# Scores of head pairs alternate row halves over four PSUM banks, with one bank each for the transposes and the attend result

## What was changed

The scores of a pair are now issued together: the two row halves alternate, and the four results of two pairs lie in four banks. The transposes and the attend result are left with one bank each in self-attention (the second names, which cross-attention and feed-forward use, point to two of the four scores banks). The transposes of a head move ahead of the scores of a later pair, the attend goes behind the odd head, and VectorE takes maxima two heads ahead and copies the transposes of one head back, behind the reciprocal. The pieces of cross-attention go into a function `beside(h)` and keep their head numbers.

```diff
-        bS, bT, bO = ([bank(f"{n}{i}") for i in range(2)] for n in "STO")
+        bS = [bank(f"S{i}") for i in range(4)]
+        bT, bO = [bank("T0"), bS[2]], [bank("O0"), bS[3]]
...
-            def scores(h):
-                b, p2, lo = h // HEADS, h % HEADS // 2, h % 2 * DH
-                if h >= 2:
-                    pe.wait_ge(exp_done, h - 1)
-                if h % HEADS == 0:
+            def scores(J):
+                b, p2 = J // PAIRS, J % PAIRS
+                if J == 1:
+                    pe.wait_ge(ln_done, 1)
+                if J >= 2:
+                    pe.wait_ge(exp_done, 2 * J - 2)
+                if p2 == 0:
                     pe.wait_ge(q_evac, b * 4 + 4)
                     pe.wait_ge(kv_evac, b * 8 + 8)
                 for t in range(QT):
-                    last = nc.tensor.matmul(bS[h % 2][:, t * S:(t + 1) * S], q[lo:lo + DH, b % 2, p2, t * P:(t + 1) * P],
-                                            k[lo:lo + DH, b % 2, p2, :], start=True, stop=True)
-                last.then_inc(s_done, 1)
+                    for e in range(2):
+                        lo = e * DH
+                        last = nc.tensor.matmul(bS[(2 * J + e) % 4][:, t * S:(t + 1) * S],
+                                                q[lo:lo + DH, b % 2, p2, t * P:(t + 1) * P],
+                                                k[lo:lo + DH, b % 2, p2, :], start=True, stop=True)
+                        if t == QT - 1:
+                            last.then_inc(s_done, 1)
 
             def transposes(h):
-                if h >= 2:
-                    pe.wait_ge(t_evac, h - 1)
+                if h >= 1:
+                    pe.wait_ge(t_evac, h)
                 pe.wait_ge(norm_done, h + 1)
...
             def attend(J):
-                if J >= 2:
-                    pe.wait_ge(o_evac, J - 1)
+                if J >= 1:
+                    pe.wait_ge(o_evac, J)
                 pe.wait_ge(t_evac, 2 * J + 2)
...
             scores(0)
             scores(1)
-            for h in range(NH2):
-                if h < NQKV:
-                    project(1, h)
-                if h + 2 < NH2:
-                    scores(h + 2)
-                if h >= 4 and h % 2 == 0:
-                    attend(h // 2 - 2)
-                if h >= 1:
-                    transposes(h - 1)
-                (pieces of cross-attention at their h)
-            attend(NJ - 2)
-            transposes(NH2 - 1)
+            for J in range(NJ):
+                if J < NQKV // 2:
+                    project(1, 2 * J)
+                transposes(2 * J)
+                beside(2 * J)
+                if J + 2 < NJ:
+                    scores(J + 2)
+                if J < NQKV // 2:
+                    project(1, 2 * J + 1)
+                transposes(2 * J + 1)
+                if J >= 1:
+                    attend(J - 1)
+                beside(2 * J + 1)
...
             maximum(0)
+            maximum(1)
             for h in range(NH2):
-                if h + 1 < NH2:
-                    maximum(h + 1)
+                if h + 2 < NH2:
+                    maximum(h + 2)
+                inverse(h)
+                if h >= 1:
+                    probs_out(h - 1)
                 if 4 <= h < NQKV:
                     kv_out(1, h - 4)
-                if h >= 2:
-                    probs_out(h - 2)
-                inverse(h)
```

More of the change, by code:

```diff
@@ L834, in transposes @@
                     for t in range(QT):
-                        last = nc.tensor.transpose(bT[h % 2][:, kt * S + t * P:kt * S + (t + 1) * P],
+                        last = nc.tensor.transpose(bT[0][:, kt * S + t * P:kt * S + (t + 1) * P],
                                                    pr[:, h % RINGP, t, kt * P:(kt + 1) * P], eye[:])
@@ L846, in attend @@
                         h = 2 * p2 + e
-                        last = nc.tensor.matmul(bO[J % 2][e * DH:(e + 1) * DH, 0:S], v[:, b % 2, kt, h * DH:(h + 1) * DH],
+                        last = nc.tensor.matmul(bO[0][e * DH:(e + 1) * DH, 0:S], v[:, b % 2, kt, h * DH:(h + 1) * DH],
                                                 prT[:, h % RINGP, kt, :], start=(kt == 0), stop=(kt == QT - 1))
@@ L976, in _, with beside @@
                     variance(0, 1)
-            scores(0)
-            scores(1)
-            for h in range(NH2):
-                if h < NQKV:
-                    project(1, h)
-                if h + 2 < NH2:
-                    scores(h + 2)
-                if h >= 4 and h % 2 == 0:
-                    attend(h // 2 - 2)
-                if h >= 1:
-                    transposes(h - 1)
+            def beside(h):
                 if h == HEADS:
@@ L1011, in _ @@
                     context_g(1)
-            attend(NJ - 2)
-            transposes(NH2 - 1)
+            scores(0)
+            scores(1)
+            for J in range(NJ):
[11 more added lines that the diff above has]
+                beside(2 * J + 1)
             cscores(0)
@@ L1089, in probabilities @@
                 for t in range(QT):
-                    last = nc.scalar.activation(pr[:, h % RINGP, t, :], bS[h % 2][:, t * S:(t + 1) * S], ACT.Exp,
+                    last = nc.scalar.activation(pr[:, h % RINGP, t, :], bS[h % 4][:, t * S:(t + 1) * S], ACT.Exp,
                                                 bias=nmax[:, h % HEADS, t:t + 1],
@@ L1096, in heads_out @@
                 act.wait_ge(av_done, J + 1)
-                nc.scalar.activation(oT[:, J // PAIRS % 2, J % PAIRS, :], bO[J % 2][:, 0:S], ACT.Copy).then_inc(o_evac, 1)
+                nc.scalar.activation(oT[:, J // PAIRS % 2, J % PAIRS, :], bO[0][:, 0:S], ACT.Copy).then_inc(o_evac, 1)
             def keys_out(part):
@@ L1222, in maximum @@
                 dve.wait_ge(s_done, h + 1)
-                nc.vector.tensor_reduce(nmax[:, h % HEADS, :], bS[h % 2][:].rearrange("p (t s) -> p t s", s=S), axis=AX.X,
+                nc.vector.tensor_reduce(nmax[:, h % HEADS, :], bS[h % 4][:].rearrange("p (t s) -> p t s", s=S), axis=AX.X,
                                         op=ALU.max, negate=True).then_inc(max_done, 1)
@@ L1234, in probs_out @@
                     dve.wait_ge(av_done, h // 2 - 1)
-                nc.vector.tensor_copy(prT[:, h % RINGP].rearrange("p a s -> p (a s)"), bT[h % 2][:]).then_inc(t_evac, 1)
+                nc.vector.tensor_copy(prT[:, h % RINGP].rearrange("p a s -> p (a s)"), bT[0][:]).then_inc(t_evac, 1)
             def residual(b, done, count, bias, added):
@@ L1307, in _ @@
                     scale_shift(1, 0)
-            probs_out(NH2 - 2)
             probs_out(NH2 - 1)
```

## The computation

```python
q = (xq @ Wq).reshape(B, N, HEADS, D_HEAD)      # N = 256, HEADS = 16, D_HEAD = 64
k = (xc @ Wk).reshape(B, S, HEADS, D_HEAD)      # self-attention: xc = xq = layer norm of x
v = (xc @ Wv).reshape(B, S, HEADS, D_HEAD)
scores = jnp.einsum('bnhd,bshd->bhns', q, k) * D_HEAD ** (-0.5)
attn = jax.nn.softmax(scores, axis=-1)
out = jnp.einsum('bhns,bshd->bnhd', attn, v).reshape(B, N, HEADS * D_HEAD)
return out @ Wo + bo
```

## The kernel as it stood

| what | value |
|---|---|
| median of three runs | 537.52 us |
| the profiled execution | 536.65 us |
| its span (slowest core, core 1) | 534.9 us |
| spans of the eight cores | 529.2 to 534.9 us |
| granted TensorE clock, mean of core 1 and of core 0 | 0.949 and 0.964 |
| first and last scores matmul | 388.9 and 476.3 us |
| TensorE busy, 417 to 429 us (second half of the first sequence) | 12.00 of 12.00 us |
| VectorE, ScalarE, GpSimd busy in the same stretch | 8.40, 4.67, 4.82 us |
| TensorE busy, 440 to 450 us, at granted clock 0.66 | 10.00 of 10.00 us |
| TensorE busy, 450 to 460 us, at granted clock 1.00 | 10.00 of 10.00 us |
| one reciprocal of VectorE in the head loop | 156 ns |

### One profiled run, no edit

One profiled execution on the slowest core, in us unless ns is written; L12 is line 12 of the kernel. 1 busy time (PEld: TensorE's weight loads), 2 busy tenths in 40 slices (PEclk: granted clock), 3 DMA queues, 4 the chain that ended last, 5 costly groups with the idle time before them and its releaser, 6 DMA issues. The chain is left out here.

```text
span 534.9 us, 5934 instructions; the slowest of 8 cores (529.2 to 534.9 us)
## 1 busy us (share of the span) xinstructions
PE 444.0 (83%) x2062; PEld 288.5 (54%) x2062; DVE 407.6 (76%) x426; ACT 306.7 (57%) x648; POOL 259.9 (49%) x184
## 2 busy tenths in 40 slices
PE   2749789988699899698998897386989989999887
PEld 1426455555465455355565565264656557665565
DVE  1029799998979999989899999997446654567644
ACT  4487368568368668657857858620354443363434
POOL 0115367757647757656666656655033332342120
PEclk9958799999799999989999999989999997999989
DMA  7920000000000000000000000000500000000000
GB/s 183 313 77 2 0 0 2 0 1 1 0 2 0 1 0 2 0 1 1 0 1 0 0 1 1 1 1 0 197 0 1 0 2 0 1 1 0 1 1 21
DMA packets 5542, 10.93 MB, mean 20 GB/s; under 512 B 900, under 2 KB 3176, under 8 KB 5416
## 3 DMA queue, kind: packets, MB, share of 16 engines
q1 hardware_dynamic: 5512, 10.54, 6.4%
HBM read 10.28 MB, written 0.26 MB: 20 GB/s over the span
## 5 line engine op out<-in xcount | busy, mean ns | idle before, releaser
L190 POOL TENSOR_TENSOR hs<-hs,Cb 128x960 f32<-128x960 f32 (+1 forms) x96 | 182.4, 1904 | 122.7 <-DVE hs L401 122.7
L401 DVE TENSOR_TENSOR_SCAN hs<-dA,psB 128x960 f32<-128x960 f32 x96 | 184.9, 1926 | 2.1
L549 PE MATMUL psY<-hs,eye 128*128 128x320 f32 (+1 forms) x512 | 150.3, 432 | 5.9 <-POOL hs L190 5.9
L305 ACT ACTIVATE dA<-dt,A 128x319 f32<-128x319 f32 x256 | 120.5, 548 | 5.8 <-DVE hs L401 5.7
L549 PEld LDWEIGHTS psY<-hs,eye 128*128 128x128 f32 x512 | 95.6, 196 | 40.6 <-POOL hs L190 9.1
L391 DVE TENSOR_TENSOR psB<-psB,dtu 128x960 f32<-128x960 f32 x96 | 99.0, 1031 | 20.4 <-PE psB L520 20.2
L520 PE MATMUL psB<-part,sel 96*128 96x320 bf16 (+2 forms) x336 | 54.2, 281 | 43.9 <-DVE hs L401 41.1
L520 PEld LDWEIGHTS psB<-part,sel 96*128 96x128 bf16 x336 | 30.5, 101 | 76.5 <-DVE hs L401 59.4
L754 POOL TENSOR_TENSOR pr<-pr,rinv 128x512 f32<-128x512 f32 x32 | 33.5, 1047 | 72.4 <-DVE rinv L1229 72.4
L291 ACT ACTIVATE Cb<-psP 128x960 f32<-128x960 f32 (+3 forms) x48 | 40.4, 841 | 22.5 <-PE psP L520 22.5
L1090 ACT ACTIVATE pr<-at_S,nmax 128x256 f32<-128x256 f32 x64 | 29.7, 473 | 26.4 <-DVE nmax L1223 26.4
(11 more groups left out here) (160 smaller groups left out, 531.3 us busy)
## 6 DMA issues: line engine op xcount, KB each, us to landing
cw<-in_cw SPq DMA_DIRECT2D x4, 512.0 KB, 9.0
ip<-in_ip SPq DMA_DIRECT2D x4, 256.0 KB, 8.0
wq<-in_wq SPq DMA_DIRECT2D x2, 512.0 KB, 8.4
wo<-in_wo SPq DMA_DIRECT2D x2, 512.0 KB, 11.3
sel<-in_sel SPq DMA_DIRECT2D x1, 768.0 KB, 7.4
Wop<-in_op SPq DMA_DIRECT2D x4, 128.0 KB
wk<-in_wk SPq DMA_DIRECT2D x1, 512.0 KB, 9.8
wv<-in_wv SPq DMA_DIRECT2D x1, 512.0 KB, 10.9
```

The lines of the kernel that those rows point to most:

```text
L190: nc.gpsimd.tensor_tensor(hs[:, (U * NP + i) % HRING, 0:n, t0:], hs[:, (U * NP + i) % HRING, 0:n, t0:], Cb[:, U % 2, n0:n0 + n, t0:], ALU. ...
L305: last = nc.scalar.activation(dA[:, i % RING, m, 1:T], dt[:, U % 2, h, 1:T], ACT.Exp, scale=A[:, a:a + 1])
L401: nc.vector.tensor_tensor_scan(hs[:, (U * NP + i) % HRING, 0:n].rearrange("p n t -> p (n t)"), dA[:, i % RING, 0:n].rearrange("p n t -> p ...
L549: last = nc.tensor.matmul(psY[h][:, t0:T], eye[:], hs[:, (U * NP + i) % HRING, m, t0:], start=(n0 + m == 0), stop=(n0 + m == NS - 1))
```

## A guess before measuring

TensorE was taken to bound the head loop. Pairs gain 14 us (six at 1.0, ten at about 0.8), waits return 1 us: net about 13 us, so 524.5 us, range 519.5 to 530.

## Measured

The kernel now needs 0.65% more time.

The changed kernel took 540.98 us (median of 11 runs), the kernel before 537.52 us in the runs beside it. The ratio of the undisturbed runs is 1.0065, with a 95% interval of 1.004 to 1.0091: slower by about 3.5 us, where 13 us less had been forecast.

A forecast was written before the change was run, and what follows sets the result against it.

The forecast's parts named there:

- two row halves side by side take half the time: Head loop scores: a pair's eight instructions take about 1.1 us instead of 2.12, at most 16 us over 16 pairs.
- the ring through one transpose bank: Pairs without projections: reciprocal, GpSimd, transposes, copy, maximum loop over two heads, 3.2 us before hand-overs, estimated 3.5 with them.
- the forecast gain: Head loop: six pairs with projections gain 1.0 us each, the ten others about 0.8 us, 14 us in all.
- the sum: Whole kernel: 14 us gained over 16 pairs, 1 us given back in waits, net about 13 us.
- waits at the cross-attention pieces: At the start, the cross-attention pieces and the last two transposes, waits should cost 1 us more than now.
- The other side of the forecast: Head loop: transposes wait for the previous copy, pauses lower the clock; pair 4.5 us, kernel about 540; slower 0.04.
- Its second half: Head loop: TensorE's pauses bring stretches of lower clock, like the one at clock 0.66.

## Afterwards

### Why the prediction was wrong

The forecast was 524.5 us (13 us less); the kernel took 540.98 us, 0.65% more than before.

**The main cause.** The change does take about 17 us of scores off TensorE, and the waits that its new order makes, with the lower clock that followed them, cost more than that. TensorE now issues the scores two heads at a time, and it reaches the transposes of an odd head and the pieces of cross-attention later against the scores: the mean of the layer norm stood behind the transposes of head 22 and the scores of head 25, and now stands behind the transposes of head 23 and the scores of head 27. VectorE takes each maximum a head earlier against the reciprocals. So the programs of VectorE and ScalarE have results that TensorE needs next standing behind work that TensorE has only just issued or not reached. Two edits that only move such work, and leave banks and matmuls as the change made them, brought the kernel from 540.98 to 522.41 us: VectorE's reciprocal ahead of the maximum gave 5.9 us, ScalarE's pieces of cross-attention one head later gave 13.0 us (of which up to 2.3 us may be no cost of the change, since the scores waited that long for an exponential before it too).

**Right: two row halves side by side take half the time.** The eight scores instructions of a pair were put at about 1.1 us from a neighbouring matmul group that uses both halves; they take 1.06 us, and the scores' busy time fell from 35.6 to 18.8 us. That this is time on the path was shown where TensorE bounds the loop: with both edits in place, putting transposes between the two halves raised the time from 522.41 us to 534.49 and 535.00 us and a pair from 3.25 to 4.30 us. The page "TensorE: Matmul & The Clock Gate" of the Trainium skill says, in "Packing small matmuls — row/col tiling", that small matmuls on different tiles of the array run concurrently; the trace agrees, with eight in the 1.06 us that four took.

**Half right: the ring through one transpose bank.** A pair of heads without projections was to take 3.5 us, and one with projections to gain a full 1.0 us. The prediction saw that VectorE's strict order closes a loop of about 3.5 us and led it through the copy of the transposes: reciprocal, multiply, transposes, copy, maximum. The chain of the changed kernel shows another one, of 3.75 us: transposes, scores, the maximum of those very scores, the reciprocal behind it, multiply, transposes. VectorE asks for the maximum of a head whose scores were issued just before, and the reciprocal that TensorE's next transposes need stands behind it although its exponential had been done for 1.3 us. Giving odd heads of the first sequence a second transpose bank changed nothing (540.82 us); exchanging reciprocal and maximum brought the pair to 3.29 us, and then a copy of the transposes does end most of what is left of TensorE's waits (4.5 of 5.7 us ahead of the transposes on core 0, with both edits). In the pairs with projections the ring also goes through a projection and its copy, and took 5.4 us, against the 5.0 that the forecast gain leaves of 6.0; the exchange brought 5.06 us. Up to head 22, core 0 gained 4.9 us where the sum has 6 x 1.0 + 5 x 0.8 = 10.

**Wrong, and the step that turned the sign: that waits at the cross-attention pieces (with those at the start and at the last two transposes) cost only 1 us more than now.** No row stood behind that price. Between the transposes of head 22 and the first scores of cross-attention the changed kernel needs 29.9 us on one core where it took 20.6, a loss of 9.2 us, where the sum has a gain of 5 x 0.8 - 1 = 3 us. By an estimate from the durations of the same work at either clock, about 6 us of the 9.2 are waits and about 3 the lower clock behind them. ScalarE has the square, the deviation and the two copies of the context product in front of the exponential of an odd head. ScalarE waited at such a piece before the change too (idle for 2.05 us ahead of the square), but TensorE had other work meanwhile and did not stand still. Now ScalarE is idle for 3.53 us there, and the exponential behind the piece is held up, though its scores are ready, until TensorE has nothing left to do without it; the next scores and the next transposes wait for it, and the pieces follow one another at pair distance, so a pair takes 5.6 us and more. With ScalarE's pieces one head later, the stretch takes 20.0 us, all at full clock. The change kept the pieces at their head numbers in all programs, and the forecast priced that at almost nothing, but TensorE's place in the order had moved against ScalarE's.

**The other side of the forecast** (a kernel at about 540 us by pauses and a lower clock) came out in its time, by luck and by another way. A slower kernel was given 0.04. It blamed the copy of the transpose before, and the copy was not what TensorE waited for. Its second half is there as a part: behind the waits of the last ten heads the granted clock on core 0 was 0.88 on average, where it had been 1.00. That is about 3 of the 9.2 us, by the estimate above; both went with the same edit.

With the two reorderings the kernel takes 522.41 us, 2 us under the forecast, which is close by luck: a wait that the kernel before had may be gone with them, and a wait for the copy of the transposes is left. The sum priced the work; it did not check that the orders of the engines let it be had.

### What to carry to other kernels

When TensorE's program is reordered, number for each other engine what it now waits for ahead of each result that TensorE needs next: a maximum of the newest scores or a piece of another stage that stands in front of such a result turns saved matmul time into waiting. Place work that waits for the newest matmul behind everything that the next matmul waits for; here two such moves were worth 18.6 us, and the matmul saving that they uncovered 12 us by itself. A side piece keeps its place in time only if it moves with the engine that feeds it, not if it keeps its head number.

### What the runs showed of the hardware beyond that

The matmuls of the two row halves need not alternate in the program. With both matmuls of the even half ahead of both of the odd half, two instructions were at work within the first 20 ns, the scores' busy time was 18.0 us against 17.9 us, and the kernels took 522.51 and 522.41 us. With the transposes between the halves they did not run side by side, and the busy time was 33.9 us. The same page of the Trainium skill says in "The mechanism" that matmuls start in program order, "strict FIFO, no reordering". The measurement does not fit that with the program as written: two instructions are at work within 20 ns, and where a head's scores are issued alone the second joins only 0.3 us behind the first. So the early one is, by this comparison, of the odd half, third in the order of the source. Whether the chip or the compiler brings the odd half forward was not tried.
